# A routed-expert kernel: the first expert tiles' loads moved, opening and bias additions reordered, unread products added on TensorE

## What was changed

It makes four moves. ScalarE issues the rows of tiles 5 to 7 one step sooner (`n == TPI - 2`), and reads the waiting point of tiles 0 to 4 once and not for each. The weights of expert 1 are loaded by ScalarE, right after the rows of tile 4, and no longer by SyncE after all scatters; SyncE begins with expert 2. In the opening, TensorE turns the second pair of batches ahead of the bias product, and VectorE and ScalarE do the first statistics, the low parts and the norm in another order; GpSimd adds the output bias at other steps. TensorE runs products of 512 columns that nobody reads (`keep_running`) in front of eight of its waits, from the last three batches of attention to the first expert tile: 4 in front of each of three, then 2, 8, 7, 11 and 5.

```diff
@@ -314,8 +314,8 @@
             sp.sem_inc(known, 1)
 
             sp.wait_ge(table_step, TABLE)
-            sp.wait_ge(split_out, 32 * (NE - 1))
-            for p in range(1, NE):
+            sp.wait_ge(weights_in, 64)
+            for p in range(2, NE):
                 if p >= SLOTS:
 
                     done = sp.value_load(upto_i[0:1, p - SLOTS:p - SLOTS + 1], min_val=1, max_val=NT + 1)
@@ -366,15 +366,16 @@
 
         def experts_scalar(act):
             act.wait_ge(due_step, 3)
+            due = act.value_load(due_i[0:1, NOW - 1:NOW], min_val=1, max_val=2)
+            due_column = (due - 1) * NOW
+            act.wait_ge(known, due)
+            pass_waits(act)
 
             def load_rows(it, t):
                 if inside(it, TPI, t, NT):
                     n = it * TPI + t
                     if n < NOW:
-                        due = act.value_load(due_i[0:1, n:n + 1], min_val=1, max_val=2)
-                        act.wait_ge(known, due)
-                        pass_waits(act)
-                        row = act.value_load(tab_i[0:1, bass.ds((due - 1) * NOW + n, 1)], min_val=0, max_val=ROWS - P)
+                        row = act.value_load(tab_i[0:1, bass.ds(due_column + n, 1)], min_val=0, max_val=ROWS - P)
                     else:
                         if n == NOW:
                             act.wait_ge(known, 2)
@@ -388,6 +389,14 @@
                 n = it * TPI + loc + 4
                 if n < NOW:
                     load_rows(it, loc + 4)
+                if n == NOW - 1:
+                    act.wait_ge(table_step, TABLE - 3)
+                    act.wait_ge(split_out, 32 * (NE - 1))
+                    act.sem_inc(weights_in, 32)
+                    for h in range(2):
+                        c0, c1 = h * EW, (h + 1) * EW
+                        act.dma_start(W[:, 2 * EW + c0:2 * EW + c1].bitcast(F32), split_w[P:2 * P, c0:c1]
+                                      ).then_inc(weights_in, 16)
 
                 t = loc + 1
                 if inside(it, TPI, t, NT):
@@ -410,7 +419,7 @@
                         act.wait_ge(down_done, it * TPI + t)
                     act.activation(HST[0][:, t % 2, :], bank(5), ACT.Copy).then_inc(ht_high, 1)
 
-                if n == TPI - 1:
+                if n == TPI - 2:
                     for t in range(NOW, TPI):
                         load_rows(0, t)
                 if n >= TPI:
@@ -454,7 +463,7 @@
 
             tile_blocks(dve, step)
 
-        def experts_tensor(pe):
+        def experts_tensor(pe, keep_running):
             pe.sem_inc(down_done, 1)
             pe.wait_ge(table_step, TABLE - 4)
             for n in range(3):
@@ -473,6 +482,7 @@
 
             def step(it, loc):
                 if it == 0 and loc == 0:
+                    keep_running(5)
                     pe.wait_ge(table_step, TABLE - 3)
                     held[0] = ring_at(it, 0)
 
@@ -644,8 +654,6 @@
                         sp.wait_ge(scattered[i], 32 * SINCE * RB // RING)
                     sp.wait_ge(x1_stored, 16 * (NU - 1))
                     sp.sem_inc(known, 1)
-                    sp.wait_ge(low_ready, 6 * NE)
-                    sp.sem_inc(weights_in, 32)
 
                 if s == 7:
                     done = (loc - 15) // 8
@@ -783,11 +791,13 @@
                         xb = X1[:, b * D:(b + 1) * D]
                         pool.tensor_tensor(xb, xb, bo_all[:, :], ALU.add).then_inc(x_biased, 1)
 
-                if s == 7 and it >= 0 and inside(it, UPI, ul + 2, NU):
-                    pool.wait_ge(xn_ready, it * UPI * UB + UB * (ul + 3))
-                    for b in range(UB):
-                        xb = X1[:, bass.ds((it * (UPI * UB) + UB * (ul + 2) + b) * D, D)]
-                        pool.tensor_tensor(xb, xb, bo_all[:, :], ALU.add).then_inc(x_biased, 1)
+                if w in (11, 15) and it >= 0:
+                    ahead = 1 if w == 11 else 2
+                    if inside(it, UPI, ul + ahead, NU):
+                        pool.wait_ge(xn_ready, it * UPI * UB + UB * (ul + ahead + 1))
+                        for b in range(UB):
+                            xb = X1[:, bass.ds((it * (UPI * UB) + UB * (ul + ahead) + b) * D, D)]
+                            pool.tensor_tensor(xb, xb, bo_all[:, :], ALU.add).then_inc(x_biased, 1)
 
                 if 10 <= w and inside(it, 2, loc // 16, NE):
                     i = w - 10
@@ -852,9 +862,6 @@
                     mask(dve.tensor_copy(bv_rep[:, :, :], bv_col[:, :].unsqueeze(2).to_broadcast([P, KC, P])))
                     mask(dve.tensor_tensor(tau_by[:, :, :], tau_all[:, :].unsqueeze(1).to_broadcast([P, 2, NB]),
                                            odd_head[:, :].unsqueeze(2).to_broadcast([P, 2, NB]), ALU.mult))
-                if at_start(it, loc, SPI - 2):
-                    weight_low(3)
-                    router_and_delta()
                 if it == 0 and loc == 1:
                     dve.wait_ge(bias_turned, 1)
                     dve.tensor_tensor(bo_all[:, :], bank(7)[:, 0:D], bo_all[:, :], ALU.add).then_inc(bias_ready, 1)
@@ -876,22 +883,15 @@
                         pass_waits(dve)
                         dve.bn_aggr(mv2[:, :], st2[:, :]).then_inc(ln2_step, 1)
 
-                if s == 2:
+                if s == 2 and it >= 0:
                     tokens_low(it, ul, 1)
 
-                if s == 0 and inside(it, UPI, ul + 2, NU):
-                    dve.wait_ge(x_in[(ul + 2) % 4], it * 16 + 16 * ((ul + 2) // 4 + 1))
-                    if inside(it, UPI, ul + 1, NU):
-                        dve.wait_ge(ln1_rstd, it * UPI * 3 + 3 * (ul + 2))
-                        dve.wait_ge(xn_ready, it * UPI * UB + UB * (ul + 2))
-                    base = it * (UPI * UB * D) + UB * (ul + 2) * D
-                    pass_waits(dve)
-                    for b in range(UB):
-                        dve.bn_stats(ln_stats[:, b, :], X1[:, bass.ds(base + b * D, D)]).then_inc(ln1_stats, 1)
-                    dve.wait_ge(ln1_stats, it * UPI * 4 + 4 * (ul + 2) + 2)
-                    pass_waits(dve)
-                    for b in range(UB):
-                        dve.bn_aggr(ln_mv[:, b, :], ln_stats[:, b, :]).then_inc(ln1_stats, 1)
+                if s == 0 and it < 0:
+                    tokens_low(it, ul, 0)
+                    tokens_low(it, ul, 1)
+
+                if s == 0 and not (it == 0 and loc == 0):
+                    first_statistics(it, ul)
 
                 if loc % 2 == 0:
                     m = loc // 2
@@ -902,12 +902,17 @@
                                           PS[:, 0:2, :].rearrange("p r (g s) -> p r g s", g=G),
                                           AX.X, ALU.max, negate=True).then_inc(max_found, 1)
 
-                if turns_ahead(it, loc):
+                if it == 0 and loc == 0:
+                    weight_low(3)
+                    router_and_delta()
+                    tokens_low(it, ul, 0)
+                    first_statistics(it, ul)
+                elif turns_ahead(it, loc):
                     tokens_low(it, ul, 0)
                     contexts_low(it, loc)
                 else:
                     contexts_low(it, loc)
-                    if s == 0:
+                    if s == 0 and it >= 0:
                         tokens_low(it, ul, 0)
 
                 if j == 3:
@@ -950,6 +955,21 @@
                                 scalar=bq_col[:, c:c + 1], in1=ts.unsqueeze(2).to_broadcast([P, UB, L]),
                                 op0=ALU.add, op1=ALU.mult)
                     ins.then_inc(pj_free, 1)
+
+            def first_statistics(it, ul):
+                if inside(it, UPI, ul + 2, NU):
+                    dve.wait_ge(x_in[(ul + 2) % 4], it * 16 + 16 * ((ul + 2) // 4 + 1))
+                    if inside(it, UPI, ul + 1, NU):
+                        dve.wait_ge(ln1_rstd, it * UPI * 3 + 3 * (ul + 2))
+                        dve.wait_ge(xn_ready, it * UPI * UB + UB * (ul + 2))
+                    base = it * (UPI * UB * D) + UB * (ul + 2) * D
+                    pass_waits(dve)
+                    for b in range(UB):
+                        dve.bn_stats(ln_stats[:, b, :], X1[:, bass.ds(base + b * D, D)]).then_inc(ln1_stats, 1)
+                    dve.wait_ge(ln1_stats, it * UPI * 4 + 4 * (ul + 2) + 2)
+                    pass_waits(dve)
+                    for b in range(UB):
+                        dve.bn_aggr(ln_mv[:, b, :], ln_stats[:, b, :]).then_inc(ln1_stats, 1)
 
             def contexts_low(it, loc):
                 bl = (loc - 8) // G
@@ -1104,7 +1124,7 @@
             def step(it, loc):
                 ul, s, j, w = loc // 8, loc % 8, loc % G, loc % 16
 
-                for n, want in ((0, SPI // 2 + 1), (1, SPI // 2 + 2), (2, SPI // 2 + 4), (3, SPI - 2)):
+                for n, want in ((0, SPI // 2 + 1), (1, SPI // 2 + 4), (2, SPI // 2 + 4), (3, SPI - 2)):
                     if at_start(it, loc, want):
                         weight_high(n)
```

(25 more changed lines are left out.)

## The program it belongs to

```python
def _L0_xcond_ref(q, k, v, tau, delta, Wq, bq, Wk, bk, Wv, bv, Wo, bo):
    # H = 16 heads of E = 16, D = 256
    qh = (q @ Wq.T + bq).reshape(B, L, H, E)
    kh = (k @ Wk.T + bk).reshape(B, S, H, E)
    vh = (v @ Wv.T + bv).reshape(B, S, H, E)
    scale = 1.0 / np.sqrt(E).astype(np.float32)
    scores = jnp.einsum('blhe,bshe->bhls', qh, kh)
    scores = scores * tau[:, None, None, :] + delta[:, None, None, :]
    a = jax.nn.softmax(scale * scores, axis=-1)
    out = jnp.einsum('bhls,bshd->blhd', a, vh).reshape(B, L, D)
    return out @ Wo.T + bo

def _L0_ffn_ref(x, router_w, w_gate, w_up, w_down):   # 8 experts, 2 for each token, hidden size 512
    xt = x.reshape(-1, D)
    logits = xt @ router_w.T
    topk_vals, topk_idx = jax.lax.top_k(logits, TOP_K)
    g = jax.nn.sigmoid(topk_vals)
    g = g / (g.sum(axis=-1, keepdims=True) + 1e-10)
    out = jnp.zeros_like(xt)
    for e in range(E):
        ge = jnp.sum(jnp.where(topk_idx == e, g, jnp.zeros_like(g)), axis=-1)
        h = jax.nn.silu(xt @ w_gate[e]) * (xt @ w_up[e])
        out = out + ge[:, None] * (h @ w_down[e])
    return out.reshape(B, S, D)

# x, ctx: (32, 128, 256) float32
x = x + _L0_xcond_ref(_layernorm(x), ctx, ctx, tau[:, None], delta, Wq, bq, Wk, bk, Wv, bv, Wo, bo)
x = x + _L0_ffn_ref(_layernorm(x), router_w, w_gate, w_up, w_down)
```

## Where the time went without the edit

| | |
|---|---|
| time, median of 3 runs | 722.72 us (719.31 to 725.66) |
| the profiled execution's own time | 721.02 us |
| its span | 719.3 us |
| TensorE matmul busy | 669.5 us, 93% of the span |
| VectorE, ScalarE, GpSimd busy | 394.9, 331.3, 347.4 us |
| chain that ended last | TensorE 80%, GpSimd 5%, issue 3%, DMA 3%, VectorE 3% |
| granted TensorE clock, 335 to 340, 340 to 360, 360 to 365 us | 0.73, 0.50, 0.88 of full speed |
| granted TensorE clock, 375 to 380, 380 to 385, 385 to 390 us | 0.83, 0.50, 0.99 |
| TensorE waits at the end of attention (line 1468, line 1423) | longest 3.1 us, and 2.4 us |
| TensorE waits for the table and for tile 0 (line 461, line 485) | 3.8 us and 1.6 us |

### Its profile

One profiled execution on the slowest core, in us unless ns is written; L12 is line 12 of the kernel. 1 busy time (PEld: TensorE's weight loads), 2 busy tenths in 40 slices (PEclk: granted clock), 3 DMA queues, 4 the chain that ended last, 5 costly groups with the idle time before them and its releaser, 6 DMA issues.

```text
span 719.3 us, 20151 instructions
## 1 busy us (share of the span) xinstructions
PE 669.5 (93%) x6771; PEld 589.8 (82%) x6771; DVE 394.9 (55%) x955; ACT 331.3 (46%) x645; POOL 347.4 (48%) x530
## 2 busy tenths in 40 slices
PE   5999999999999999986488999999999999999994
PEld 4888888888888888975367888888888888888884
DVE  4566786867677777745432444444444444444442
ACT  3476776777676867664121333233233323332330
POOL 4344568677675767565631324143324323333333
PEclk9999999999999999998598999999999999999999
DMA  5306356472919182631477364744574373333321
GB/s 176 129 18 247 108 206 208 163 252 96 311 54 356 58 307 78 244 111 41 131 254 230 64 210 63 222 67 119 160 224 63 51 227 62 47 52 55 59 36 13
DMA packets 54017, 100.17 MB, mean 139 GB/s; under 512 B 7192, under 2 KB 44192, under 8 KB 50336
## 3 DMA queue, kind: packets, MB, share of 16 engines
q1 hardware_dynamic: 29520, 71.82, 28.2%
q0 software_dynamic: 13296, 16.86, 13.8%
q10 hardware_dynamic: 11104, 10.19, 5.3%
HBM read 53.66 MB, written 46.10 MB: 139 GB/s over the span
## 4 chain that ended last, share of the span: by engine, by line
PE 80%; POOL 5%; issue 3%; DMA 3%; DVE 3%; ACT 2%; SPq 2%; ACTq 1%; POOLq 0%; DVEq 0%
PE PS L498 28%; PE PS L522 14%; PE PS L1360 6%; PE PS L1296 4%; PE PS L511 4%; PE PS L1330 3%; PE PS L1367 3%; PE PS L1302 3%; PE PS L1385 3%; PE PS L485 2%; PE PS L1315 2%; PE PS L1460 1%; PE PS L1353 1%; DMA w_raw<-in_L_ffn_w_down_dram 1%; POOL routed_rows L747 1%
## 5 line engine op out<-in xcount | busy, mean ns | idle before, releaser
L360 POOL DMA_INDIRECT out_dram<-V,META x71 | 110.1, 1550 | 226.2 <-DMA out_dram<-V,META 121.8
L498 PE MATMUL PS<-W,XST_high 128*128 x568 | 185.5, 408 | 0.0
L437 DVE TENSOR_TENSOR w_raw<-PS,w_raw 128x512 f32<-128x512 f32 x71 | 49.2, 692 | 183.1 <-ACT w_raw L404 183.1
L404 ACT ACTIVATE w_raw<-PS 128x512 f32<-128x512 f32 x71 | 42.5, 598 | 171.9 <-PE PS L498 171.9
L498 PEld LDWEIGHTS PS<-W,XST_high 128*128 128x128 f32 x568 | 103.5, 192 | 18.3
L498 PE MATMUL PS<-W,XST_low 128*128 x284 | 113.1, 398 | 0.0
L522 PE MATMUL PS<-W,HST_high 128*128 x568 | 109.2, 290 | 0.8 <-DVE V L452 0.8
L1231 ACT ACTIVATE AT<-PS,delta_col 128x1024 f32<-128x1024 f32 x64 | 71.3, 1115 | 37.4 <-PE PS L1315 37.4
L522 PEld LDWEIGHTS PS<-W,HST_high 128*128 128x128 f32 x568 | 86.4, 188 | 1.1 <-issue 1.0
L901 DVE TENSOR_REDUCE NM<-PS 128x8 f32<-128x1024 f32 x64 | 78.0, 1219 | 9.9 <-PE PS L1308 8.0
L747 POOL DMA_INDIRECT routed_rows<-XP,slot x64 | 63.7, 995 | 34.4 <-issue 18.3
(11 more groups left out here) (166 smaller groups left out, 1290.1 us busy)
## 6 DMA issues: line engine op xcount, KB each, us to landing
split_weights<-W SPq DMA_DIRECT2D x14, 1536.0 KB, 7.9
W<-split_weights SPq DMA_DIRECT2D x14, 1536.0 KB
X<-routed_rows ACTq DMA_DIRECT2D x71, 129.0 KB, 2.5
X<-in_x_dram SPq DMA_DIRECT2D x16, 256.0 KB, 3.4
w_raw<-in_L_ffn_w_gate_dram SPq DMA_DIRECT2D x8, 512.0 KB
w_raw<-in_L_ffn_w_up_dram SPq DMA_DIRECT2D x8, 512.0 KB
w_raw<-in_L_ffn_w_down_dram SPq DMA_DIRECT2D x8, 512.0 KB
out_dram<-X SPq DMA_DIRECT2D x16, 256.0 KB
```

The lines of the kernel that those rows point to most:

```text
L360: pool.indirect_dma_start(out_by_token, bass.IndirectOffsetOnAxis(ap=META[:, t % TPI, 1:2].bitcast(U32), axis=0), YS[:, t % TPI, :], None, ...
L404: act.activation(SG[:, t % 2, :], bank(2 * (t % 2)), ACT.Silu).then_inc(silu_ready, 1)
L437: dve.tensor_tensor(HS[:, t % 2, :], bank(2 * (t % 2) + 1), SG[:, t % 2, :], ALU.mult).then_inc(h_ready, 1)
L498: ins = pe.matmul(bank(2 * (t % 2) + n), XST[a][:, t % 2, k * P:(k + 1) * P], W[:, bass.ds(w0 + (b * EW + (2 * k + n) * F), F)], start=(k ...
```

## Forecast, written ahead of the run

TensorE, busy for 93% of the span, sets the end; the gain lies in holes before tile 5. Some 8 us for tile 5's start plus 1 us of clock behind it: 722.7 - 9 = 713.7 us, between 708.5 and 719 us.

## Timing with the edit

The edit saved 0.53% of the run time.

| | before | changed |
|---|---|---|
| median | 719.64 us (15 runs, 716.88 to 725.66) | 716.19 us (15 runs, 713.97 to 720.43) |
| the profiled execution's own time | 721.02 us | 714.05 us |
| its span | 719.3 us | 712.3 us |
| TensorE matmul busy | 669.5 us | 670.6 us |

The ratio is 0.9947, 95% interval 0.9929 to 0.9966: 3.8 us less.

The account below looks back on a forecast made before the run.

Parts of the forecast that it names:

- Start of tile 5: Expert stage: tile 5 starts near 372 us, not 380.6 us; some 8 us, containing the gains ahead of it.
- Expert 1's load: Last scatters: the load now competes with them and gives some 1 us back of about 1.5 us pulled forward.
- The rows: Rows of tile 5: issued about 367 us once all scatters have landed, 5 us to landing, against 6.9 us measured before.
- The opening: Start of the kernel: the new order saves about 1 us of a wait of 1.42 us.
- The unread products: Waits up to tile 0: they hold the clock, giving 2.4 us for tile 0, 0.7 output projection, 1.4 other short pieces.
- Clock behind the wait for tile 5: Gate and up product behind that wait, 4.56 us at half clock against 2.75 us at full: 1 us gained.
- The strongest way to the other side: Expert 1's load delays last scatters and tile 5's rows by 8 us or more, unread products overrun short waits: 725 us.

## Review

### Why the prediction was right and where it was wrong

The main cause of the measured outcome: the kernel is only 3.8 us faster (ratio 0.9947), because the early load of expert 1's weights gives back most of what the reordered opening and bias additions gain. The reordering alone made the kernel 8.1 us faster (0.9888, 95% interval 0.9832 to 0.9945); the whole change with that one load put back behind the scatters took 710.2 us, ratio 0.9840, some 7.7 us better than the change, and the intervals (0.978 to 0.990 and 0.993 to 0.997) don't meet.

The forecast was 713.7 us, faster by 9 us. The direction and the range (708.5 to 719 us) held, the size was more than twice what was measured, and "faster by over 1%" was given 0.66 where 0.5% came. That the range held was partly luck: it was laid around 722.7 us, the median of three runs of the kernel before, where fifteen runs have 719.6 us. As a gain it was 3.7 to 14.2 us, and 3.8 us lies at its very edge; 9 us off 719.6 us would be 710.6 us, and the changed kernel took 716.2 us.

- Start of tile 5, forecast near 372 us: it came at 373.0 us, and the span behind it kept its length (339.3 against 338.7 us). That TensorE's wait for these rows is what sets the end was right. The number came out by errors that offset each other: both transfers (the next two points) were priced too low, and so, in the other direction, were the opening and the bias additions (the point behind them). It was also reckoned from one execution of the kernel before that was 1.4 us slower than its median, and the median moved by 3.8 us only, where the profiled executions differ by 7.0 us.
- Expert 1's load was priced at 1 us of delay to the scatters. This is the step that failed most. From the last context's turning to the landing of all scatters and padding rows it took 38.8 us, 5.6 us more than the 33.2 us before; padding rows needed 11.9 us from issue to landing and not 3.8 us, scatters 5.9 and not 3.4 us. With this load alone put back, padding needed 3.3 us and the stretch was 31.2 us, 7.6 us less than in the change. Without unread products the stretch was 40.6 us with the early load and 33.8 us without it. The Trainium skill, DMA: Bandwidth & Descriptors, "Issuing engines are not separate DMA queues", says that transfers started by ScalarE, SyncE and GpSimd run on the same 16 DMA engines and interleave; the trace agrees, as a load on ScalarE's queue tripled the landing time of writes on SyncE's.
- The rows were given 5 us from issue to landing, since one of two weight loads had been moved away. They took 8.7 us: expert 2's load starts 0.6 us ahead of them (363.6 and 364.2 us), and one load of 3 MB is enough; with both loads behind the scatters they took 9.3 us. With expert 2's load held back until the rows were there, they needed 2.2 us, TensorE's wait fell from 12.0 to 7.0 us, and the kernel took 710.2 us, ratio 0.9874 (0.9808 to 0.9940).
- The opening was priced at 1 us, read off one wait of 1.42 us, and the bias additions had no term at all. With the two alone, TensorE was 4.6 us ahead of before at the first context and 7.8 us at the 29th of 32. In the opening of the changed kernel the first 24 products of the projections started 2.0 us sooner (11.71 against 13.71 us), since VectorE no longer waits for the second load of x and does its statistics ahead of them, and took 3.14 us in place of 5.49 us. In the attention stage four waits, 2.6 us in all, for a layer norm that had queued behind the bias additions on GpSimd are gone. That these additions are the cause of the 3.2 us between the two contexts is read from the waits, and from the diff, which changes nothing else there; no run had them alone.
- The unread products were to hold the clock up to tile 0 and save some 4.5 us. The clock part was right: granted 1.00 from 340 to 350 us where before had 0.50, though it was 0.70 from 335 to 340 us, where seven unread products took 3.0 us and overran their wait. The Trainium skill, TensorE: Matmul & The Clock Gate, "Part 1: The HAM clock gate", says that a gate passes all or part of the clock's pulses by how busy the array has been; the trace agrees, with TensorE at work here and mostly idle there. But the end did not get it: without these products the changed kernel took 717.3 us, ratio 0.9945, no different within about 2.5 us, because TensorE then stood 11.7 us for the rows instead of 12.0 us. On the kernel before they gave 1.9 us.
- Clock behind the wait for tile 5, forecast to give 1 us back: it gave nothing, since the wait was longer than before, 12.0 us. The clock fell to 0.50 in it, and the gate and up product behind it (tile 4's) took 5.12 us against 4.56 us.
- The strongest way to the other side, an early load that delays the last scatters by 8 us or more, was the right mechanism, and its size was nearly reached, by the 7.6 us of the load put back. But the opening and the bias additions, which the forecast had made small, paid for it.

Left open: what of the opening's 4.6 us is order and what is the level of the clock in a given execution (in one of six profiled runs of the new order the 24 products took 4.77 us, and a kernel with the old order was 1.2 us ahead of the profile of before in one), and what the change would take with both weight loads held back, which was not tried. Issuing the rows of tiles 5 to 7 one step sooner was not taken back alone either. In the changed kernel TensorE had finished tile 3's gate and up product, the old point of issue, at some 359 us, and the scatters and padding landed at 363.6 us, so that in this trace the old place would have let the rows go as soon.

### What to carry to other kernels

Ask of every load that is moved forward what else is on the DMA engines then, and whether anyone waits for that sooner than for the load: expert 1's weights were needed, as an estimate from 71 tiles for 8 experts, some nine tiles into the stage, and the last writes to the table, which their load slowed, at once. A lead won on the busiest engine is worth only what the next transfer leaves of it, so the moment at which that transfer can be issued has to be followed back first, here to the last scatter. And small elementwise work on a side engine can have a price where a short chain runs through the same engine. An issue that has to wait holds up what stands behind it on its engine, here tile 4's rounding on ScalarE.

### What was not expected of the hardware

In the first 20 us the granted clock of these traces doesn't tell fast products from slow ones. Before, 5 to 20 us:

```profile
5.00:20.00 15.00, 11.32 (x49) 9.85 (x49) 8.15 (x25) 5.90 (x12) 5.15 (x11) 1.00 0.54 166
```

The row says 1.00, but the 24 products of 256 columns in that stretch took 5.49 / 24 = 229 ns each, where in the changed kernel, whose row says 1.00 as well, they took 3.14 / 24 = 131 ns. That the clock stood at its lower level for part of the 5.49 us is read from these durations and not shown otherwise. In this stretch the durations are to be read and not that column.
